# Down products of a transformer layer in two parts, key-value sums in another PSUM bank

**Profiler page.** The page is one execution under the profiler, slowest core; times in us unless marked ns, Lnnn a source line. Parts: engine busy times, 40 slices in busy tenths (PEclk is TensorE's granted clock), DMA queues, the critical chain, the costliest instruction groups (busy, mean ns, idle before and its releaser), DMA issues.

```text
span 647.1 us, 13005 instructions
## 1 busy us (share of the span) xinstructions
PE 566.8 (88%) x4715; PEld 471.7 (73%) x4715; DVE 436.1 (67%) x1330; ACT 252.0 (39%) x472; POOL 312.6 (48%) x313
## 2 busy tenths in 40 slices
PE   6988786569999999998998796999999999998981
PEld 4777663469999999998958674777766676775750
DVE  4579778983444444443348686788788888878793
ACT  3133246003333333333440335444344444436754
POOL 4864401887677777777641344222223332224331
PEclk9999899778999999998998899999999999999997
DMA  8990001126988999897269100000100100000001
GB/s 293 415 375 17 10 24 34 50 55 180 282 283 273 290 266 292 271 287 226 85 203 410 68 1 2 13 7 18 28 4 0 32 12 4 16 18 1 2 1 65
DMA packets 29568, 79.45 MB, mean 123 GB/s; under 512 B 7104, under 2 KB 12096, under 8 KB 29264
## 3 DMA queue, kind: packets, MB, share of 16 engines
q1 hardware_dynamic: 23088, 65.66, 29.6%
q0 software_dynamic: 6432, 13.16, 7.0%
HBM read 62.57 MB, written 16.25 MB: 122 GB/s over the span
## 4 chain that ended last, share of the span: by engine, by line
PE 61%; DVE 25%; issue 6%; DMA 3%; ACT 2%; POOL 1%; SPq 0%; DVEq 0%; ACTq 0%; POOLq 0%
PE bank L814 16%; PE bank L1002 9%; PE bank L990 8%; PE bank L824 8%; DVE stats L267 3%; DVE arena L1778 2%; DVE arena L306 2%; PE bank L966 2%; PE bank L893 2%; PE bank L573 2%; DMA ring<-returned_rows 1%; DVE mv L271 1%; PE bank L1098 1%; PE bank L794 1%; PE bank L808 1%
## 5 line engine op out<-in xcount | busy, mean ns | idle before, releaser
L282 POOL TENSOR_TENSOR rstd<-veps,minus_half 128x4 f32<-128x4 f32 x52 | 53.9, 1037 | 227.0 <-DVE veps L275 221.3
L814 PE MATMUL bank<-hidden,ring 128*128 128x160 f32 x768 | 118.6, 306 | 1.4 <-DVE hidden L1852 1.4
L814 PEld LDWEIGHTS bank<-hidden,ring 128*128 128x128 f32 x768 | 109.7, 195 | 1.8 <-DVE hidden L1852 1.8
L1864 DVE TENSOR_TENSOR hidden<-bank,hidden 128x480 f32<-128x480 f32 x64 | 42.1, 657 | 99.0 <-ACT hidden L1249 99.0
L1482 POOL DMA_INDIRECT returned_rows<-x1t,scatter_all x80 | 79.7, 996 | 27.9 <-issue 21.0
L1249 ACT ACTIVATE hidden<-bank 128x480 f32<-128x480 f32 x64 | 36.5, 570 | 91.0 <-PE bank L814 91.0
L1314 ACT ACTIVATE arena<-bank,layer_cols 128x512 f32<-128x512 f32 x64 | 43.8, 686 | 60.6 <-PE bank L990 60.6
L1475 POOL DMA_INDIRECT arena<-dispatch_rows,gather_all x50 | 53.1, 1061 | 29.4 <-DVE scatter_all L1810 14.1
L824 PE MATMUL bank<-hidden,ring 128*128 128x160 f32 x384 | 63.3, 301 | 0.5 <-DVE hidden L1864 0.5
L1002 PE MATMUL bank<-ring,arena 128*128 128x128 f32 x512 | 60.0, 275 | 1.4 <-issue 1.4
L1002 PEld LDWEIGHTS bank<-ring,arena 128*128 128x128 f32 x512 | 58.4, 192 | 2.5 <-issue 2.4
(11 more groups left out here) (234 smaller groups left out, 1066.6 us busy)
## 6 DMA issues: line engine op xcount, KB each, us to landing
ring<-in_ew SPq DMA_DIRECT2D x64, 576.0 KB, 5.2
returned_rows<-zeros SPq DMA_DIRECT2D x16, 512.0 KB, 15.0
arena<-returned_rows SPq DMA_DIRECT2D x6, 512.0 KB, 12.8
hidden<-returned_rows SPq DMA_DIRECT2D x4, 512.0 KB, 5.6
ring<-returned_rows SPq DMA_DIRECT2D x4, 512.0 KB, 9.9
ring<-in_l1w SPq DMA_DIRECT2D x8, 256.0 KB, 2.6
returned_rows<-x1t,scatter_all POOLq DMA_INDIRECT x80
shared<-in_xr SPq DMA_DIRECT2D x1, 1024.0 KB, 7.9
```

The lines of the kernel that those rows point to most:

```text
L282: pool.tensor_tensor(rstd[:, s, :], veps[:, s, :], minus_half[:], ALU.pow).then_inc(sem(f"rstd{which}_ready"), 1)
L814: mm = pe.matmul(bank[2 * (n % 2) + part][:, CAP * f:CAP * f + CAP], ring[:, n % RING, P * (FB * part + f):P * (FB * part + f) + P], E["xt ...
```

**Old kernel.**

- median of 3 runs: 646.83 us (646.12 to 649.01)
- profiled execution: 648.9 us, span 647.1 us
- PE busy over the span: 566.8 us (88%)
- DVE, ACT, POOL busy over the span: 436.1, 252.0, 312.6 us
- slot from 487.33 to 501.54 us (14.21 us): PE busy 13.56, DVE 11.62, ACT 6.22, POOL 4.52 us
- granted PE clock in that slot: 1.00
- longest waits of PE from 450 to 580 us: turns (L893) for `apply_norm2` (DVE L306): 2.7 us in 8 times; query projection (L909) for `norm1_columns` (ACT L1276): 1.1 us in 2 times
- longest wait of DVE from 450 to 580 us: `residual2` (L2039) for the down products (PE L1002): 11.5 us in 9 times

**Reference program.**

```python
def _encoder_layer(x, Wq, bq, Wk, bk, Wv, bv, Wo, bo, W1, b1, W2, b2, ln1_s, ln1_b, ln2_s, ln2_b):
    b, t, d = x.shape
    h = _layernorm(x, ln1_s, ln1_b)
    q = (h @ Wq + bq).reshape(b, t, H, DK)
    k = (h @ Wk + bk).reshape(b, t, H, DK)
    v = (h @ Wv + bv).reshape(b, t, H, DK)
    attn = _linear_attention(q, k, v).reshape(b, t, d)
    x = x + (attn @ Wo + bo)
    h = _layernorm(x, ln2_s, ln2_b)
    h = jax.nn.relu(h @ W1 + b1) @ W2 + b2
    return x + h

def _linear_attention(q, k, v):
    qp = jax.nn.elu(q) + 1.0
    kp = jax.nn.elu(k) + 1.0
    kv = jnp.einsum('bshd,bshm->bhmd', kp, v)
    ksum = jnp.sum(kp, axis=1)
    z = 1.0 / (jnp.einsum('blhd,bhd->blh', qp, ksum) + EPS_ATTN)
    return jnp.einsum('blhd,bhmd,blh->blhm', qp, kv, z)
```

**Modification.** TensorE's `down(t-3)` stood as one piece of 16 products behind `turn_norm2(t-2)`. Now token tiles 0 and 1 stand in front of `attend(t-1)`, and tiles 2 and 3 in front of `turn_norm2(t-2)`. `sum_kv` writes bank 2 in place of bank 5, and the waits that guard the two banks change with it. The lists of ScalarE, VectorE and GpSimd keep their order.

```diff
             def sum_kv(n, k, g):
                 pe.wait_ge(sem("kp_ready"), n + 1)
-                if k == 0:
-                    pe.wait_ge(sem("base_ready"), GROUPS)
-                elif k >= 2:
-                    pe.wait_ge(sem("x_ready"), n + 2 if k < ITEMS - 1 else ITEMS + 1)
+                if k >= 2:
+                    pe.wait_ge(sem("mid_ready"), n)
...
-                        mm = pe.matmul(bank[5][...
+                        mm = pe.matmul(bank[2][...
...
-            def down(n, k, g, l):
-                pe.wait_ge(sem("sw_then_down_in"), 16 * (l + 2))
-                pe.wait_ge(sem("relu_ready"), FFB * (n + 1))
-                if k < ITEMS - 2:
-                    pe.wait_ge(sem("kvm_ready"), n + 3)
-                else:
+            def down(n, k, g, l, tiles=range(GT)):
+                if 0 in tiles:
+                    pe.wait_ge(sem("sw_then_down_in"), 16 * (l + 2))
+                    pe.wait_ge(sem("relu_ready"), FFB * (n + 1))
                     pe.wait_ge(sem("x_ready"), GROUPS + n)
-                for t in range(GT):
+                for t in tiles:
...
-                mm.then_inc(sem("down_mm"), 1)
+                if GT - 1 in tiles:
+                    mm.then_inc(sem("down_mm"), 1)
...
                 turn_norm1(t, k, g)
+                down(t - 3, k - 3, (g - 3) % GROUPS, layer_of(l, k, 3), (0, 1))
                 attend(t - 1, k - 1, (g - 1) % GROUPS)
                 project(t, k, g, layer_of(l, k, 0))
                 turn_attention(t - 1, k - 1, (g - 1) % GROUPS)
+                down(t - 3, k - 3, (g - 3) % GROUPS, layer_of(l, k, 3), (2, 3))
                 turn_norm2(t - 2, k - 2, (g - 2) % GROUPS)
-                down(t - 3, k - 3, (g - 3) % GROUPS, layer_of(l, k, 3))
                 output(t - 1, k - 1, (g - 1) % GROUPS, layer_of(l, k, 1))
                 up(t - 2, k - 2, (g - 2) % GROUPS, layer_of(l, k, 2))
...
             def mask_kv(n, g):
                 v.wait_ge(sem("kvsum_mm"), n + 1)
-                kvs = bank[5][:, 0:2 * (QUAD + 1)].rearrange("p (b n) -> p b n", b=2)
+                kvs = bank[2][:, 0:2 * (QUAD + 1)].rearrange("p (b n) -> p b n", b=2)
```

More of the change, by code:

```diff
@@ L924, in sum_kv @@
                 pe.wait_ge(sem("kp_ready"), n + 1)
-                if k == 0:
-                    pe.wait_ge(sem("base_ready"), GROUPS)
-                elif k >= 2:
-                    pe.wait_ge(sem("x_ready"), n + 2 if k < ITEMS - 1 else ITEMS + 1)
+                if k >= 2:
+                    pe.wait_ge(sem("mid_ready"), n)
                 for t in range(GT):
                     for j in range(P // QUAD):
-                        mm = pe.matmul(bank[5][QUAD * j:QUAD * j + QUAD, (QUAD + 1) * (t // 2):(QUAD + 1) * (t // 2 + 1)],
+                        mm = pe.matmul(bank[2][QUAD * j:QUAD * j + QUAD, (QUAD + 1) * (t // 2):(QUAD + 1) * (t // 2 + 1)],
                                        B["kp"][:, g, t, QUAD * j:QUAD * j + QUAD], zrow(g)[:, 1, t, j, :],
```

**Effect.** Slower: a run takes 2.1% more time than it did.

The changed kernel takes 659.96 us (median of 9 runs, 658.98 to 664.54), against 646.89 us for the kernel before in the same comparison (10 runs). The ratio is 1.0209, with a 95% interval of 1.0182 to 1.0235: 13.1 us, 2.1% slower. The direction was as forecast. The forecast time of 668.5 us was too long, and 661.0 us, the lower end of the range, lies 1 us above the median.

A forecast was written before the change was run, and what follows sets the result against it. The prediction took TensorE to set the pace before and a circle through all engines after: 16.1 us against 14.27 us, 12 times, about 22 us more, plus 0 to 1 us at the last slot: 668.5 us, between 661.0 and 674.0 us.

The forecast's parts named there:

- The change removes no work and can only fill gaps: On TensorE, busy 13.56 us of a 14.27 us slot: no product removed; the largest gap, before the second norm's turn, is 0.37 us.
- ScalarE's list chains the keys' exponential to the late turn, and VectorE to the exponential: ScalarE takes the second norm's columns before the keys' exponential, so this and VectorE's key features wait for the late turn.
- VectorE stands idle in front of the key features, TensorE in front of the first norm's turn: Where the new waits would show in a slot: on VectorE and on TensorE; no separate size given.
- The new circle is 16.1 us: One slot's chain of waits through the engines: 8.4 + 2.34 + 0.7 + 4.70 us, against 14.27 us before, 1.8 us more.
- 8.4 us from the first turn to the second norm's turn: On TensorE: the turn began 5.30 us behind the first; 3.6 us of down added, 0.5 us taken off for filled gaps.
- 2.34 us to the key features: From the second norm's turn to the start of VectorE's key features, read from the trace (506.71 to 509.05).
- 0.7 us of these: VectorE's work on the key features, put at 0.7 us, before the second residual.
- 4.70 us from the second residual to the next slot's first turn: Second residual, statistics, GpSimd's power and the next item's first norm, read from the trace (510.98 to 515.68).
- 0.5 us off for gaps that the moved products fill: On TensorE, ahead of the second norm's turn: the moved down products fill gaps, so the turn comes 0.5 us sooner.
- 12 circles: The longer circle runs in slots 3 to 14, 12 times, about 22 us more in all.
- 0 to 1 us more at the last slot: At the last slot the key-value sums wait for the first residual: an allowance of 0 to 1 us.
- The other way that the prediction named: ScalarE not held; TensorE's 13.56 us sets the slot, 12 slots save 0.7 us each: 638.5 us; over 0.5% faster, chance 0.03.

**Why the direction was right and the size too large.**

The main cause of the 13.1 us is a wait that one engine's fixed order handed to another. With all of `down` ahead of it, the turn (the transposition) of the second norm on TensorE comes 2.65 us later in the slot (7.95 instead of 5.30 us behind the first norm's turn). ScalarE takes the columns of the second norm, which need this turn, before the exponential of the keys, which doesn't. So VectorE waits about 1.95 us a slot (17.5 us in 9 slots) for an exponential whose input had long been ready. Everything behind it on VectorE, down to the next item's first norm, shifts, and the slot grows from 14.23 to 15.40 us. Taking the exponential ahead of the columns brought the changed kernel from 660.0 to 644.0 us; the same edit in the kernel before left it at 647.5 us. With only half of `down` ahead of the turn, and the attention as late as in the changed kernel, the time was 638.5 us; with all of it ahead of the turn and the attention early again, 673.2 us. With the old order and the new bank it was 647.0 us.

The steps of the prediction, one by one:

- **The change removes no work and can only fill gaps.** Right: TensorE is busy for 566.8 us in both profiles.
- **ScalarE's list chains the keys' exponential to the late turn, and VectorE to the exponential.** Right, and shown by the waits and by the two reorderings of ScalarE's list.
- **VectorE stands idle in front of the key features, TensorE in front of the first norm's turn.** Right: 1.93 us and 1.08 us in the slot of the changed kernel from 491.99 us. TensorE's waits are in fact in three places: that turn, 0.4 us in front of the key-value sums, which now wait for the first residual, and 0.25 us or more in front of `up`, which waits for ScalarE's columns. The prediction had the second only for the last slot and the third not at all; neither lies on the circle.
- **The new circle is 16.1 us** (8.4 us from the first turn to the second norm's turn, 2.34 us to the key features, 0.7 us of these, 4.70 us from the second residual to the next slot's first turn). The circle, the chain of waits that closes once in a slot, was the right one, but this is the step that failed, by its size: it measured 15.34 us in the slot from 491.99 us and 15.33 to 15.52 us over eleven slots, 15.40 us in the mean. The term most at fault is the first, 8.4 us, which measured 7.95 us. I had taken 0.5 us off for gaps that the moved products fill, but they filled 0.92 us (5.30 + 3.57 - 7.95, where 3.57 us is `down` from its start to that of the next product): 0.17 us between the first turn and the attention, 0.25 us between the attention and the projection, and 0.52 us between the attention's turn and the second norm's turn, less 0.02 us in between. In the kernel before only 0.37 us of the last was marked as idle, but from start to start the gap gave up more. The other terms were each a little too long as well: from the turn to the key features 2.16 us against 2.34, the key features 0.61 us against 0.7, from the residual to the next turn 4.62 us against 4.70. The 0.7 us is the length of the operation, and the next one starts 0.61 us behind its start. The 2.34 and 4.70 us were read in one slot of the kernel before in which both are long: six of its eleven slots have 2.22 to 2.28 us and nine have 4.62 or 4.63 us. The changed kernel has such long slots too, as that from 507.33 us (15.52 us). The four errors add up to 0.8 us in the slot from 491.99 us and to 0.7 us in the mean, and 12 times 0.7 us is 8.4 us, about the whole miss (668.5 less 660.0 us). The busy time of 13.56 us, put to the slot from 501.41 us, was that of the slot before it; that slot has 13.60 us.
- **12 circles.** Right: from the turn of slot 3 to that of slot 15 the two traces differ by 14.33 us (186.26 against 171.93). The forecast was 12 times 1.8 us, 21.6 us. The first of the twelve ran in both kernels partly at a lower granted clock (0.89 and 0.91) and took 16.88 against 15.37 us.
- **0 to 1 us more at the last slot.** Nearly nothing came: 0.04 us, and behind the last attention both traces take 59.71 us to the end. The stages ahead of slot 3 were 2.47 us shorter in the changed kernel's profiled execution. The code there is the same, and that point lies between 397.65 and 400.62 us in all the versions that were profiled, so this is scatter. 14.33 + 0.04 - 2.47 makes 11.90 us, the difference of the two spans (659.0 less 647.1). The medians differ by 13.1 us; the profiled execution of the kernel before took 649.0 us, 2.1 us more than its median.

The other way that the prediction named, a ScalarE that isn't held by the late turn, a slot of TensorE's own 13.56 us and 638.5 us in all, is what taking the keys' exponential first set up. The slot was 14.01 us and the time 644.0 us: TensorE was busy for 13.63 us and waited 0.37 us in front of `up` for the second norm's columns. That the version with half of `down` ahead of the turn took 638.5 us is a coincidence; its slot is 13.62 us.

The range was cut too close: an error of 0.2 us in each of four terms of a circle that runs 12 times is 9.6 us in the end, and the errors all had the same sign.

The Trainium skill says in "Perfetto Trace Analysis", section "Sequencer Loop", that a sequencer reads its next instruction, queues it for the engine, and that the engine's instruction then waits for its semaphore. The trace agrees: the exponential stood behind the columns for 2.3 us (499.05 to 501.36 us) with its input ready.

The same page says, in "Identifying the Most-Contended Engine", that one should optimise the engine with the highest occupancy first. Here that is TensorE (busy for 86% of the span, its weight loads for 72%, VectorE for 66%), and filling its gaps is what the change does; half of it won 8 us (638.5 us), and all of it lost 13 us, because the circle then ran through VectorE and ScalarE, which were busy for only 11.9 and 6.2 us of a 15.3 us slot.

**What to carry to other kernels.**

When work is moved in one engine's list, follow not only what waits for the moved work but also what is pushed back, and on each engine behind it look at what stands next in the list: an instruction whose own input is ready inherits the wait. Half a move can be the best one: with half of `down` in front of the attention and the rest left behind the turn, gaps were filled and the time fell to 638.5 us; with all of it ahead of the turn, the delay (2.65 us) was larger than the slack (the 1.24 us that VectorE had waited for `down` anyway). For the size of a new circle, take each term from start to start and over several slots, not from one, and give the range the sum of the small errors times the number of rounds.

**What the runs showed of the hardware.**

VectorE's short operation that adds epsilon to four variances (L275, 128x4) took 0.17 us in one place of the slot and 1.07 us in another. The timeline of the changed kernel:

```profile
493.35 1.27 POOL L1521 TENSOR_TENSOR x1t<-shared,ring 128x512 f32<-128x512 f32 x1
493.57 1.07 DVE L275 TENSOR_SCALAR veps<-mv 128x4 f32<-128x4 f32 x1
...
504.86 0.17 DVE L275 TENSOR_SCALAR veps<-mv 128x4 f32<-128x4 f32 x1
```

The long one ends at 494.64 us, 0.02 us after GpSimd's addition (494.62 us). It is so in each slot from 415 to 575 us: in the changed kernel it took 1.07 to 1.18 us and in the kernel before 0.79 to 0.90 us, and it ended 0.02 to 0.04 us behind GpSimd's addition. With the keys' exponential first, where GpSimd's addition starts earlier against it, it took 0.25 to 0.48 us, and 0.17 us in the one slot where the addition had 0.07 us left. VectorE's statistics beside GpSimd's additions (L267, L271) took 0.86 and 0.38 us, as long as where GpSimd rests. The Trainium skill says in "GPSIMD Engine Reference", section "Specifications", that GpSimd's SBUF interfaces are shared with VectorE and contend with VectorE's instructions that run in a 2-port mode or have two SBUF inputs. The rows agree in that one of VectorE's operations is held and others aren't; in which mode each ran, they don't show. In the changed kernel this cost nothing, since the division behind it waited 0.52 us longer for the attention. In the kernel before, the division followed it without a wait (503.98 us), and TensorE waited 0.37 us for the second norm behind the division; whether a shorter operation would have shortened that slot, no run shows. No run removed GpSimd's addition, so the cause is read from the rows alone.

The dips of TensorE's granted clock in the later slots of the slowest version, with all of `down` between the two turns (673.2 us), were the other surprise. Between 390 and 405 us, where TensorE had been idle for up to 3 us at a time, all versions but one (half of down behind the turn) show a clock below 1.00. But the slot from 530.04 us fell to 0.90 after six slots at 1.00 with the same work; in it the query projection's line (L909) took 2.04 us in place of 1.10. The rows don't say why, and no run here tells.
